# Storing x0 twice in DRAM and dealing the gathers out anew in a DLRM interaction kernel

## The chip, the cores and the metric

One core of one Trainium2 chip runs the kernel. The metric is the device time of one execution in microseconds (us); a program on one core has one such time for each run, and the median over runs is what is compared. The core's engines are TensorE (PE, matrix products), VectorE (DVE), ScalarE (ACT), GpSimd (POOL) and SyncE (SP), which here only issues DMAs. Each runs its own instruction list and waits for the others by semaphores. The core has 16 DMA engines.

## The reference

For each of 512 samples, 32 ids pick one row of 16 numbers from each of 32 tables. The stack of these rows, `x0` (32 fields x 16 dimensions), goes through three layers of pairwise products, whose sums then feed a small perceptron.

```
e = stack(tbl_0[ids[:, 0]], ..., tbl_31[ids[:, 31]])          # (512, 32, 16)
x0 = e; xk = x0; outs = []
for W in (W0, W1, W2):                                        # (32, h, 64), h = 32, 64, 64
    xk = relu(einsum('bmd,bhd,mhk->bkd', x0, xk, W))
    outs.append(sum(xk, axis=2))
z = concatenate(outs, axis=1)                                 # (512, 192)
h = maximum(concatenate([z, dense_ctx], 1) @ W_top1 + b_top1, 0)
h = maximum(h @ W_top2 + b_top2, 0)
y = h @ W_top3                                                # (512, 1), all float32
```

## The kernel before, in words

The batch is cut into 4 tiles of 128 samples, and each tile into two pairs of 8 dimensions (`PC` = 1024 columns), so there are 8 pairs, numbered p = 0 to 7; pair p belongs to tile p // 2.

For each pair and layer the products `x0 x xk` are made on DVE or POOL and contracted on PE. For layers 1 and 2 the contraction has 16 tiles of 128 rows, worked two at a time: 8 units, at positions 0 to 7. At most positions DVE multiplies (line 409, into `z`); at two or three positions of a layer, named in `POOL_AT`, POOL does (line 374, into `pz`). Layer 0 has 3 units for each pair (`l0`, line 394), all on DVE, from tiles `left` and `ring`. PE (line 595) contracts a unit as soon as it is made. ACT evacuates the finished layer out of `y_ps`: it spreads it to `x_ps` (which DVE multiplies from) and then to `xdup` (POOL's copy), both on line 482, and writes `xs` for the sums.

The other factor, x0, has to lie in the 128 partitions in a shifted, overlapping order: partition 8a+b of ring tile j of unit u holds row 2u + j + 2a + b of x0. So each tile of 128 samples is first written to a DRAM tensor, `x0_dram`, of 66 rows of 8 KB (the 32 fields twice and two more, so that shifted reads need no wrap), and read back from there. Writing it is `store_x0` on ACT's queue: two DMAs of 256 KB and one of 16 KB (lines 499 and 501). Reading it is on SP's queue: for each pair one `load_left` (line 283) and 8 `load_unit` of two DMAs each (line 289), 512 KB a DMA, into a ring of 14 slots. Ahead of the even pairs SP waits for `x0_stored`, that is for all stores of that tile (line 326), and each later load waits until its slot has been read for the last time. The units are loaded in the order 0, 2, 1, 3 to 7, and `l0` needs units 0, 2 and 1.

x0 of the first tile is put together with one-hot matrices for 13 tables and 19 gathers; tiles 1 to 3 take 32 gathers each. A gather is an indirect DMA issued by POOL (line 354). 51 of them are issued at the start, for tiles 0 and 1. The 64 of tiles 2 and 3 are dealt out by the table `GATHERS`: the key (layer, pair) says after which piece of POOL's products they are issued, the value how many. In POOL's list they stand between the products, so a product behind them waits until they are issued. Once a tile is gathered, PE transposes it (`transposes`, line 608), ACT copies it from `t_ps` to `x0t` (line 506) and issues the stores. For tiles 2 and 3 the transposes stand inside layer 2 of pairs 2 and 4, ahead of the unit at position `TRANSPOSE_AT`. For tile 1 they stand ahead of layer 2 of pair 0.

The order on every engine is written out by hand: layer 1 of pair p, layer 0 of pair p+1, layer 2 of pair p. In pair 0, layer 0 of pair 1 comes after five units of layer 2. Nothing is planned by costs.

Of the kernel before, what the change touches and what calls it, by code (L numbers as in the profile page):

```python
# [5 lines left out]
F32 = mybir.dt.float32  # L6
# [5 lines left out]
BATCH, FIELDS, DIM = 512, 32, 16  # L12
HID = 64
P = 128
TILES = BATCH // P
ROW = DIM * P
CH = 512
PC = 2 * CH
PAIRS = 2 * TILES
KT = FIELDS * HID // P  # L20
UNIT = 2
# [13 lines left out]
X0ROWS = A_STEP * 15 + B_LEFT * 7 + 1  # L35
# [30 lines left out]

GATHERS = {(2, 0): 11, (1, 1): 13, (1, 2): 14, (1, 3): 13, (1, 4): 13}
assert sum(GATHERS.values()) == 2 * FIELDS

TRANSPOSE_AT, DENSE_AT, MLP3_AT = 2, 4, 1  # L70

# [87 lines left out]
def program(nc, dense_ctx, ids, tables, w_top1, b_top1, w_top2, b_top2, w_top3, w0, w1, w2, out):  # L159
    ctx = ExitStack()  # L160
    with ctx:
# [5 lines left out]

        x0_dram = nc.dram_tensor("x0_dram", (TILES, X0ROWS, ROW), F32)
        w0_a = nc.dram_tensor("w0_a", (X0ROWS, W0_COLS, HID), F32)
# [8 lines left out]
        x0t = sb("x0t", [P, 4, P])  # L178
        left = sb("left", [P, PC])
# [69 lines left out]
        x0_stored = sem("x0_stored")  # L249
# [26 lines left out]

        STORES = 3
        block = ctx.enter_context(nc.Block())

        @block.sync  # L280
        def _(sp):
            def load_left(p):
                sp.dma_start(left[:, :], bass.AP(x0_dram, (p // 2) * X0ROWS * ROW + p % 2 * PC,
                                                 [[A_STEP * ROW, 16], [B_LEFT * ROW, 8], [1, PC]])).then_inc(left_loaded, 16)

            def load_unit(p, u):
                slot = slot_of(p, u)
                for j in range(UNIT):
                    sp.dma_start(ring[:, slot, j, :],
                                 bass.AP(x0_dram, ((p // 2) * X0ROWS + UNIT * u + j) * ROW + p % 2 * PC,  # L290
                                         [[A_STEP * ROW, 16], [B_STEP * ROW, 8], [1, PC]])).then_inc(unit_loaded[slot], 16)
# [185 lines left out]
        def _(act):  # L477
# [17 lines left out]
            def store_x0(tile):  # L495
                act.wait_ge(x0t_ready, tile + 1)
                base = tile * X0ROWS * ROW
                for row in (0, FIELDS):
                    act.dma_start(bass.AP(x0_dram, base + row * ROW, [[P, P], [8 * ROW, 4], [1, P]]), x0t[:, :, :]).then_inc(x0_stored, 16)
                rest = X0ROWS - 2 * FIELDS  # L500
                act.dma_start(bass.AP(x0_dram, base + 2 * FIELDS * ROW, [[P, rest * DIM], [1, P]]), x0t[0:rest * DIM, 0, :]).then_inc(x0_stored, 16)

# [255 lines left out]
```

## Time and profile before

| what | us |
|---|---|
| median of 3 runs | 392.48 |
| lowest and highest run | 391.6 and 393.02 |
| the profiled execution, its own time | 388.32 |
| its span, first to last instruction | 386.5 |
| PE busy | 330.6 |
| DVE busy | 304.3 |
| POOL busy | 290.3 |
| ACT busy | 99.9 |

The span is cut by what one execution did; 1.8 us of the execution's own time lie outside it. Busy times of different engines overlap. PE, DVE and POOL hand work to one another all the time, so a busy share alone does not say which of them sets the time of a stretch; what ends last there does. Line numbers are those of the kernel before. Times in rows count from the first instruction.

### The profile page before, as it was taken

The numbers are of one execution on the slowest core, as the hardware profiler recorded it, in microseconds if no ns is written. First come the engines' busy times: TensorE is split into PE (matmuls) and PEld (weight loads), VectorE is DVE, ScalarE is ACT, GpSimd is POOL, SyncE is SP. The second block draws the span as 40 slices with busy tenths as digits, with TensorE's granted clock in tenths as the row PEclk, the third lists the DMA queues.
The fourth block names the chain that finished last, engine by engine and source line by source line (L and its number), as shares of the span: only waits on it lengthen the run. The fifth ranks groups of instructions, "written<-read, shape, count | busy, mean of one in ns | idle before, by whom it ended". The sixth has DMA issues, their size and how long they took to land.

```text
span 386.5 us, 4405 instructions
## 1 busy us (share of the span) xinstructions
PE 330.6 (86%) x1722; PEld 135.9 (35%) x1722; DVE 304.3 (79%) x160; ACT 99.9 (26%) x188; POOL 290.3 (75%) x159
## 2 busy tenths in 40 slices
PE   4757074947886967999999999999999999998997
PEld 4657011212221312344334233533342335332445
DVE  6951057829997699887998999889989998995810
ACT  0001005023050280026302800660055006505102
POOL 5777787307889889988998898899709984499840
PEclk9996668976996998999999999999999999999999
DMA  6794999999979999998699999987999999600000
GB/s 153 192 282 128 244 258 258 247 246 296 328 208 240 252 245 249 249 244 214 183 271 272 270 273 272 245 225 202 251 251 253 258 261 267 167 0 1 2 0 0
DMA packets 43016, 81.69 MB, mean 211 GB/s; under 512 B 16339, under 2 KB 24800, under 8 KB 42930
## 3 DMA queue, kind: packets, MB, share of 16 engines
q1 hardware_dynamic: 24970, 75.11, 75.4%
q10 hardware_dynamic: 14346, 5.36, 5.5%
q0 software_dynamic: 3680, 0.95, 2.4%
q8 instruction: 13, 0.21, 0.3%
q14 instruction: 7, 0.06, 0.1%
HBM read 79.23 MB, written 5.35 MB: 219 GB/s over the span
## 4 chain that ended last, share of the span: by engine, by line
PE 41%; POOL 38%; issue 15%; ACT 2%; DMA 2%; DVE 1%; POOLq 0%; DVEq 0%
PE y_ps L595 35%; POOL emb L354 25%; POOL pz L374 14%; PE m_ps L665 2%; PE m_ps L656 2%; DMA emb<-in_tbl,idx 2%; PE m_ps L657 1%; PE m_ps L640 1%; DVE z L409 1%; ACT x_ps L482 1%; ACT xdup L482 0%; PE m_ps L638 0%; DVE zin L423 0%; DVE ring L427 0%; PE t_ps L608 0%
## 5 line engine op out<-in xcount | busy, mean ns | idle before, releaser
L409 DVE TENSOR_TENSOR z<-x_ps,ring 128x2048 f32<-128x2048 f32 x92 | 204.6, 2280 | 29.9 <-ACT x_ps L482 19.5
L374 POOL TENSOR_TENSOR pz<-xdup,ring 128x2048 f32<-128x2048 f32 x36 | 163.1, 4564 | 45.9 <-ACT xdup L482 39.0
L595 PE MATMUL y_ps<-z,wl 128*64 128x512 f32 x736 | 173.7, 609 | 17.6 <-DVE z L409 16.5
L354 POOL DMA_INDIRECT emb<-in_tbl,idx x115 | 126.3, 1098 | 35.8 <-issue 33.4
L595 PEld LDWEIGHTS y_ps<-z,wl 128*64 128x64 f32 x736 | 52.6, 140 | 125.5 <-issue 102.7
L595 PE MATMUL y_ps<-pz,wl 128*64 128x512 f32 x288 | 71.4, 618 | 7.9 <-POOL pz L374 7.9
L482 ACT ACTIVATE x_ps<-y_ps 64x512 f32<-64x512 f32 x64 | 36.5, 570 | 135.5 <-PE y_ps L595 134.9
L394 DVE TENSOR_TENSOR z<-left,ring 128x2048 f32<-128x2048 f32 (+1 forms) x24 | 55.7, 2362 | 20.0 <-DMA ring<-x_dram 16.8
L595 PE MATMUL y_ps<-z,w0s 128*64 128x512 f32 x160 | 39.2, 631 | 12.2 <-DVE z L394 12.2
L595 PEld LDWEIGHTS y_ps<-pz,wl 128*64 128x64 f32 x288 | 20.8, 140 | 51.4 <-issue 37.1
L482 ACT ACTIVATE xdup<-y_ps 64x512 f32<-64x512 f32 x64 | 37.9, 592 | 1.0
L423 DVE TENSOR_REDUCE zin<-xs 128x128 f32<-128x1024 f32 x12 | 23.4, 1948 | 11.8 <-ACT xs L493 11.8
L493 ACT ACTIVATE xs<-y_ps 128x512 f32<-128x512 f32 x24 | 14.3, 598 | 68.0 <-PE y_ps L595 67.6
L595 PEld LDWEIGHTS y_ps<-z,w0s 128*64 128x64 f32 x160 | 11.2, 143 | 35.5 <-issue 29.7
L438 DVE TENSOR_TENSOR ring<-x_ps,ring 125x1024 f32<-125x1024 f32 (+1 forms) x13 | 16.3, 1315 | 2.3 <-PE x_ps L683 2.3
L656 PE MATMUL m_ps<-zin,wt 128*128 128x128 f32 x72 | 11.2, 292 | 0.0
L482 ACT ACT_TABLE_LOAD x1 | 1.3, 1283 | 35.3 <-issue 35.3
L656 PEld LDWEIGHTS m_ps<-zin,wt 128*128 128x128 f32 x72 | 8.9, 190 | 3.5 <-issue 2.4
L551 ACT ACTIVATE dense_t<-m_ps 16x128 f32<-16x128 f32 x4 | 1.1, 267 | 34.9 <-PE m_ps L678 34.9
L701 PE MATMUL m_ps<-ring 125*16 125x128 f32 x128 | 6.9, 273 | 3.0 <-DVE ring L438 3.0
L608 PE MATMUL t_ps<-ident,emb 128*128 128x128 f32 x16 | 3.5, 361 | 6.1 <-DMA emb<-in_tbl,idx 6.1
L683 PE MATMUL x_ps<-ident,idsf 128*128 128x128 f32 x26 | 4.6, 358 | 4.7 <-DVE idsf L429 4.7
(44 smaller groups left out, 98.6 us busy)
## 6 DMA issues: line engine op xcount, KB each, us to landing
ring<-x_dram SPq DMA_DIRECT2D x128, 512.0 KB, 15.8
left<-x_dram SPq DMA_DIRECT2D x8, 512.0 KB, 9.6
x_dram<-x0t ACTq DMA_DIRECT2D x8, 256.0 KB, 2.5
emb<-in_tbl,idx POOLq DMA_INDIRECT x115
w_h<-in_L_rec_W ACTq DMA_DIRECT2D x2, 512.0 KB, 7.8
wl<-w_h SPq DMA_DIRECT2D x4, 256.0 KB
wt<-in_W_top SPq DMA_DIRECT2D x2, 384.0 KB
w_h<-in_L_rec_W ACTq DMA_DIRECT2D x2, 336.0 KB, 8.7
```

Source lines behind the costliest of these rows:

```text
L354: pool.indirect_dma_start(out=emb[:, tile % 2, DIM * t:DIM * (t + 1)], out_offset=None, in_=tables[t], in_offset=bass.IndirectOffsetOnAxis ...
L374: pool.tensor_tensor(out=pz[:, unit.index % PZR, :, :], in0=xdup[:, source.spread, None, :].broadcast_to([P, UNIT, PC]), in1=ring[:, slot, ...
L394: dve.tensor_tensor(out=z[:, unit.index % ZR, 0:n, :], in0=left[:, None, :].broadcast_to([P, n, PC]), in1=ring[:, slot, 0:n, :], op=ALU.mu ...
L409: dve.tensor_tensor(out=z[:, unit.index % ZR, :, :], in0=x_ps[:, source.spread, None, :].broadcast_to([P, UNIT, PC]), in1=ring[:, slot, :, ...
L423: dve.tensor_reduce(out=zin[:, layer, :], in_=xs[:, layer:ODD + 1:ODD - layer, :].rearrange("p h (d b) -> p b h d", b=P), op=ALU.add, axis ...
L438: dve.tensor_tensor(out=onehot[t], in0=ids_ps[0:HP, None, P * at:P * (at + 1)].broadcast_to([HP, c, P]), in1=row_f[:, k, 0:c, None].broadc ...
L482: op = act.activation(dst[HID * half:HID * (half + 1), place, CH * c:CH * (c + 1)], y_ps[HID * c:HID * (c + 1), bank, :], ACT.Relu)
L493: act.activation(xs[:, ODD if p % 2 else layer, :], y_ps[:, job.bank, :], ACT.Relu).then_inc(xs_ready, 1)
L595: op = pe.matmul(y_ps[HID * c:HID * (c + 1), bank, :], weights, products[:, CH * c:CH * (c + 1)], start=start, stop=stop)
L656: pe.matmul(m_ps[:, m, :], wt1[:, lay, cols], zin[:, lay, :], start=lay == 0, stop=False)
L665: op = pe.matmul(m_ps[:, m, :], wt2[:, t, P * m:P * (m + 1)], h1[:, t, :], start=t == 0, stop=t == M1 - 1)
L701: op = pe.matmul(hot_ps[upper][row:row + width, q, :], rows, onehot[t][:, c, :], start=c == 0, stop=c == hot_c[t] - 1)
```

## The change

There are two DRAM tensors for x0 instead of one. ACT stores each tile of 128 samples into both, with six DMAs instead of three, and SP waits for all six. The first ring tile of every unit (j = 0) is read from copy 0, the second (j = 1) from copy 1, `left` from copy 0. What is read, and the number and size of the loads, stay.

The 64 gathers of tiles 2 and 3 are dealt out as 8 after layer 1 of pair 0, 2 after its layer 2, and 14, 14, 14, 12 after layer 1 of pairs 1 to 4 (before: 11 after layer 2 of pair 0, and 13, 14, 13, 13). POOL makes no product in layer 1 of pair 0, so the first 8 follow the 51 gathers of the start directly.

The transposes of tiles 2 and 3 stand ahead of position 5 of layer 2, before it was position 2.

```
-GATHERS = {(2, 0): 11, (1, 1): 13, (1, 2): 14, (1, 3): 13, (1, 4): 13}
+GATHERS = {(1, 0): 8, (2, 0): 2, (1, 1): 14, (1, 2): 14, (1, 3): 14, (1, 4): 12}
-TRANSPOSE_AT, DENSE_AT, MLP3_AT = 2, 4, 1
+TRANSPOSE_AT, DENSE_AT, MLP3_AT = 5, 4, 1
...
-        x0_dram = nc.dram_tensor("x0_dram", (TILES, X0ROWS, ROW), F32)
+        x0_dram = [nc.dram_tensor(f"x0_dram{n}", (TILES, X0ROWS, ROW), F32) for n in range(2)]
...
-        STORES = 3
+        STORES = 6
...
-                sp.dma_start(left[:, :], bass.AP(x0_dram, (p // 2) * X0ROWS * ROW + p % 2 * PC,
+                sp.dma_start(left[:, :], bass.AP(x0_dram[0], (p // 2) * X0ROWS * ROW + p % 2 * PC,
...
-                                 bass.AP(x0_dram, ((p // 2) * X0ROWS + UNIT * u + j) * ROW + p % 2 * PC,
+                                 bass.AP(x0_dram[j], ((p // 2) * X0ROWS + UNIT * u + j) * ROW + p % 2 * PC,
...
-                base = tile * X0ROWS * ROW
-                for row in (0, FIELDS):
-                    act.dma_start(bass.AP(x0_dram, base + row * ROW, [[P, P], [8 * ROW, 4], [1, P]]), x0t[:, :, :]).then_inc(x0_stored, 16)
-                rest = X0ROWS - 2 * FIELDS
-                act.dma_start(bass.AP(x0_dram, base + 2 * FIELDS * ROW, [[P, rest * DIM], [1, P]]), x0t[0:rest * DIM, 0, :]).then_inc(x0_stored, 16)
+                base, rest = tile * X0ROWS * ROW, X0ROWS - 2 * FIELDS
+                for copy in x0_dram:
+                    for row in (0, FIELDS):
+                        act.dma_start(bass.AP(copy, base + row * ROW, [[P, P], [8 * ROW, 4], [1, P]]), x0t[:, :, :]).then_inc(x0_stored, 16)
+                    act.dma_start(bass.AP(copy, base + 2 * FIELDS * ROW, [[P, rest * DIM], [1, P]]), x0t[0:rest * DIM, 0, :]).then_inc(x0_stored, 16)
```

POOL's list from the gathers of the start to layer 1 of pair 2, before (`emb<-in_tbl,idx` is a gather, `pz<-xdup,ring` a product):

```order
L354 DMA emb<-in_tbl,idx 128x16 x51
L374 TENSOR_TENSOR pz<-xdup,ring 128x2048 x2
L354 DMA emb<-in_tbl,idx 128x16 x11
L374 TENSOR_TENSOR pz<-xdup,ring 128x2048 x2
L354 DMA emb<-in_tbl,idx 128x16 x13
```

The same now; the source has one more line above these, so each line number is one higher:

```order
L355 DMA emb<-in_tbl,idx 128x16 x59
L375 TENSOR_TENSOR pz<-xdup,ring 128x2048 x2
L355 DMA emb<-in_tbl,idx 128x16 x2
L375 TENSOR_TENSOR pz<-xdup,ring 128x2048 x2
L355 DMA emb<-in_tbl,idx 128x16 x14
```

Nine gathers left the place between the products of layer 2 of pair 0 and those of layer 1 of pair 1; eight stand ahead of both, and one behind.

PE's list at layer 2 of pair 2, before (`t_ps<-ident,emb` are the transposes of tile 2, `y_ps<-z,w0s` is layer 0 of pair 3, four instructions are one unit):

```order
L595 MATMUL y_ps<-z,w0s 64x512 x10
L595 MATMUL y_ps<-z,wl 64x512 x8
L608 MATMUL t_ps<-ident,emb 128x128 x4
L595 MATMUL y_ps<-z,wl 64x512 x4
L595 MATMUL y_ps<-pz,wl 64x512 x4
L595 MATMUL y_ps<-z,wl 64x512 x8
L595 MATMUL y_ps<-pz,wl 64x512 x4
```

The same now:

```order
L596 MATMUL y_ps<-z,w0s 64x512 x10
L596 MATMUL y_ps<-z,wl 64x512 x12
L596 MATMUL y_ps<-pz,wl 64x512 x4
L596 MATMUL y_ps<-z,wl 64x512 x4
L609 MATMUL t_ps<-ident,emb 128x128 x4
L596 MATMUL y_ps<-z,wl 64x512 x4
L596 MATMUL y_ps<-pz,wl 64x512 x4
```

The transposes moved behind three more units (positions 2, 3 and 4). With them move the copy and the stores of ACT, and the loads of SP that wait for the stores.

## Rows read from the trace of the kernel before

**Rows 1.** The page: busy time of the engines, chain by engine.

```profile
PE 330.6 (86%) x1722; PEld 135.9 (35%) x1722; DVE 304.3 (79%) x160; ACT 99.9 (26%) x188; POOL 290.3 (75%) x159
PE 41%; POOL 38%; issue 15%; ACT 2%; DMA 2%; DVE 1%; POOLq 0%; DVEq 0%
```

**Rows 2.** Stretches: length, busy time of each engine, PEclk, DMA share, GB/s.

```profile
49.00:57.00 8.00, 6.37 (x16) 1.53 (x16) 4.33 (x3) 0.00 (x0) 6.78 (x5) 0.59 1.04 260
57.00:80.00 23.00, 15.38 (x60) 4.41 (x60) 16.13 (x9) 5.24 (x9) 11.24 (x12) 0.93 1.04 244
87.00:107.00 20.00, 16.40 (x66) 5.25 (x68) 20.00 (x9) 4.67 (x9) 16.35 (x7) 0.85 1.05 312
160.00:340.00 180.00, 178.37 (x868) 68.06 (x866) 168.93 (x78) 60.81 (x116) 142.90 (x63) 1.00 0.95 241
```

**Rows 3.** Timeline, ACT and SP: stores and first load of tile 0.

```profile
33.63 0.96 ACTq L499 DMA_DIRECT2D x_dram<-x0t  x2
34.62 0.61 ACTq L501 DMA_DIRECT2D x_dram<-x0t  x1
37.16 0.55 SPq L283 DMA_DIRECT2D left<-x_dram  x1
```

**Rows 4.** Timeline, DVE, pair 0; in brackets the idle time before and its releaser.

```profile
47.55 2.29 DVE L394 TENSOR_TENSOR z<-left,ring 128x2048 f32<-128x2048 f32 x1 [13.15 <-DMA ring<-x_dram]
60.55 15.61 DVE L409 TENSOR_TENSOR z<-x_ps,ring 128x2048 f32<-128x2048 f32 x7 [3.53 <-ACT x_ps L482]
79.46 2.29 DVE L409 TENSOR_TENSOR z<-x_ps,ring 128x2048 f32<-128x2048 f32 x1 [3.30 <-DMA ring<-x_dram]
```

**Rows 5.** Timeline, POOL, 89 to 143 us.

```profile
89.29 9.03 POOL L374 TENSOR_TENSOR pz<-xdup,ring 128x2048 f32<-128x2048 f32 x2 [17.70 <-ACT xdup L482]
114.79 9.01 POOL L374 TENSOR_TENSOR pz<-xdup,ring 128x2048 f32<-128x2048 f32 x2
142.93 18.14 POOL L374 TENSOR_TENSOR pz<-xdup,ring 128x2048 f32<-128x2048 f32 x4
```

**Rows 6.** POOL's gathers 123.9 to 142.9 us, grouped by line: count, busy, mean, idle.

```profile
L354 POOL DMA_INDIRECT emb<-in_tbl,idx x13 | 15.3, 1177 | 3.8 <-issue 3.8
```

**Rows 7.** Timeline, ACT and PE, 107 to 151 us.

```profile
107.91 2.40 ACT L482 ACTIVATE xdup<-y_ps 64x512 f32<-64x512 f32 x4
119.37 3.68 PE L595 MATMUL y_ps<-pz,wl 128*64 128x512 f32 x8 [4.51 <-POOL pz L374]
147.54 3.48 PE L595 MATMUL y_ps<-pz,wl 128*64 128x512 f32 x8 [2.13 <-POOL pz L374]
```

**Rows 8.** DMA issues, tile 1's last store (91.31 us): count, KB, us to landing.

```profile
x_dram<-x0t ACTq DMA_DIRECT2D x1, 16.0 KB, 19.2
```

**Rows 9.** Timeline, SP and DVE, pair 2.

```profile
110.55 0.51 SPq L283 DMA_DIRECT2D left<-x_dram  x1
130.88 1.22 DVE L394 TENSOR_TENSOR z<-left,ring 128x1024 f32<-128x1024 f32 x1 [0.98 <-PE y_ps L595]
```

**Rows 10.** The chain in order of time: start, us, what (8 records are one unit).

```profile
185.35 17.32 PE y_ps L595 x80
```

**Rows 11.** Timeline, PE: tile 2's and tile 3's transposes.

```profile
184.69 0.66 PE L608 MATMUL t_ps<-ident,emb 128*128 128x128 f32 x4
258.92 0.66 PE L608 MATMUL t_ps<-ident,emb 128*128 128x128 f32 x4 [0.70 <-DMA emb<-in_tbl,idx]
```

**Rows 12.** Timeline, tiles 2 and 3: ACT's copy, DVE.

```profile
186.64 0.59 ACT L506 ACTIVATE x0t<-t_ps 128x512 f32<-128x512 f32 x1
204.95 5.61 DVE L394 TENSOR_TENSOR z<-left,ring 128x2048 f32<-128x2048 f32 x3
212.29 4.49 DVE L409 TENSOR_TENSOR z<-x_ps,ring 128x2048 f32<-128x2048 f32 x2 [1.73 <-ACT x_ps L482]
276.21 9.16 DVE L394 TENSOR_TENSOR z<-left,ring 128x2048 f32<-128x2048 f32 x3
```

**Rows 13.** DMA issues: pair 4's last load that `l0` needs (issued 194.75 us).

```profile
ring<-x_dram SPq DMA_DIRECT2D x1, 512.0 KB, 14.0
```

## The prediction

> **What bounds the kernel now.** I read the page first: PE is busy 86% of the span, DVE 79%, POOL 75%, and the chain that ended last runs over PE for 41% and POOL for 38% [rows 1]. So PE does not bind everywhere. The timeline of each engine says where it does. From 160 to 340 us PE is busy for 178.37 of 180 us at a granted clock of 1.00 [rows 2]; before that it waits again and again. Its last wait ahead of that stretch ends at 147.54 [rows 7]. Whatever is gained or lost ahead of that passes to the end nearly whole, and behind it counts only what opens a new gap in PE.
>
> Ahead of 147 us there are two bounds. From 37.16 to 79.46 us it is the loads of pair 0: DVE waits 13.15 us for the first unit and 3.30 us for the last one [rows 4], while the DMA engines are full (share 1.04) and move only 244 to 260 GB/s [rows 2]. From 89.29 us it is POOL: it sits idle for 17.70 us until ACT's `xdup` [rows 5], then makes two products, issues 11 gathers, makes two products, issues 13 gathers. PE waits 4.51 us for the product that begins at 114.79, and 2.13 us for the one that begins at 142.93 [rows 5, 7].
>
> **The change part by part**
>
> *Gathers.* The 8 that move ahead of layer 2 of pair 0 fall into the 17.70 us of idle time [rows 5] and cost nothing: a gather and the gap behind it take (15.3 + 3.8) / 13 = 1.47 us where other traffic disturbs them [rows 6], so 8 take at most 11.8 us. If that cover were gone they would cost those 11.8 us. Two gathers are left ahead of layer 1 of pair 1. Its product then waits for `xdup`, ready at 107.91 + 2.40 = 110.31 us [rows 7], and no longer for the gathers, which held it until 114.79 [rows 5]: 4.48 us earlier, and PE's wait of 4.51 us is gone. Behind it 14 gathers stand instead of 13, +1.47 us. The product at 142.93, on which PE's full stretch hangs, comes 4.48 - 1.47 = 3.0 us earlier. The extra gather of pair 3 (+1.47 us) lies ahead of products that have this lead, and the one less in pair 4 gives it back: nothing.
>
> *Three more stores for each tile.* For tile 0, ACT issues three stores in 0.96 + 0.61 = 1.57 us [rows 3], and SP's first load follows the last landing. Three more put that load 1.6 us later, and all of pair 0 hangs on it: +1.6 us. For tile 1 the stores land 19.2 us after issue, since the load queue is full beside them [rows 8]. SP's next load is at 110.55, when they have landed [rows 9]. Twice the bytes: the extra half megabyte needs 1.5 to 2 us of all DMA engines at any of the rates of rows 2, and at worst as long as the last store waited, 19.2 us. I take +2 us and the shift of what precedes. DVE's third `l0` product of pair 2, at 130.88 [rows 9], is then fed at about 129, within the 3 us that POOL still takes to its own product: no cost on top.
>
> The Trainium skill, DMA: Bandwidth & Descriptors, section Queues, rings and completion order, says that a DMA engine takes turns between queues packet by packet. The 19.2 us of a 16 KB store beside a full load queue agrees with that.
>
> *Two copies to read from.* This is the term that decides, and no row shows it. All loads read the same 66 rows, each partition the same rows as its neighbours, and two DMAs that follow each other read nearly the same ones. Whether it is this overlap that holds them to 244 to 260 GB/s the trace does not tell. It does show that the same loads can do better: from 87 to 107 us, when loads and stores mix, the engines move 312 GB/s at the same share [rows 2]. So the bounds are: no gain (250 GB/s, the mean of 260 and 244), and 312 GB/s. A loss is possible too, if two copies share less; I bound it by the same distance downward. I take 285 GB/s, the middle of 260 and 312, a factor of 250 / 285 = 0.88. Pair 0: the first unit came 10.4 us after the first load (37.16 to 47.55), the last one 31.9 us after that [rows 3, 4]. The 31.9 us shrink by 12%, 3.8 us, and of the 10.4 us about half are transfer, 0.6 us: -4.4 us. With the 1.6 us of the stores the last unit comes 2.8 us earlier, at 76.7, and DVE has done its seven others at 60.55 + 15.61 = 76.2 [rows 4]. So -2.8 us net of the stores.
>
> The Trainium skill, same page, section Bandwidth, gives 341 GB/s for 1 MB and 425 GB/s for 16 MB. No run here shows such a rate for x0. By 341 GB/s the loads of pair 0 would end an estimated 8.2 us earlier, and the whole time would be 2 to 5 us less than forecast.
>
> *Transposes three units later.* PE spends 17.32 / 10 = 1.73 us on a unit at full clock [rows 10], so they come 5.2 us later. For tile 2, ACT was not free at 184.69 + 0.66 [rows 11]; it copied at 186.64 [rows 12]. Now PE is done at 190.5 and ACT is free: the copy comes 4.1 us later, the stores take 1.5 us more, together 5.6 us. The load that feeds the third `l0` product of pair 4 landed at 194.75 + 14.0 = 208.75 [rows 13], and that product ran at 209.35, the last of the three that begin at 204.95 [rows 12]. The slack is 0.6 us. With the faster pace (0.7 us back, since this stretch ran quicker already) it lands at 213.65 relative to PE's stream and ends at 214.9. DVE's next product, at 212.29 [rows 12], is 2.6 us late, and PE after it: +2.6 us. For tile 3 PE's wait of 0.70 us for the gathers goes [rows 11], -0.7 us. Its loads have more slack: DVE's three `l0` products of pair 6 take 9.16 us, where those of pair 4 take 5.61 [rows 12], so one is held up by something else for 3.5 us. That and some 1.5 us of faster pace cover the delay of 5.4 us but for fractions: nothing.
>
> *Sum.* -3.0 - 2.8 + 2.6 - 0.7 = -3.9 us on the profiled execution's 388.32, so 384.4. The median of the runs stands 4.2 us above the profiled one; the same shift gives **388.6 us**.
>
> **The rivals**
>
> *A, the pace stays* (250 GB/s). This is the one on the slower side. For it speaks that inside one DMA the overlap of rows is not touched, and that a second tensor has the same row pitch. Pair 0 is then 1.6 us later. Pair 2's loads start some 6 us later at the old pace, so DVE ends `l0` of pair 2 about 5 us later and the 3.0 us of POOL are eaten: 0 at 147.54. Tile 2 costs 3.3 us, since nothing comes back, tile 3 costs 1.2 (5.4 less the 3.5 us and some slack as in tile 2), and the 0.7 us go: +3.8 us, 396.3. It decides for any pace below some 262 GB/s. The Trainium skill, DMA: Bandwidth & Descriptors, section Latency and other measured facts, says that a large power-of-two row pitch slows copies, and suspects the channels of the memory. Both copies have the 8 KB pitch of the one before; by that rule the pace would stay.
>
> *C, the pace reaches 312 GB/s everywhere.* Pair 0's last unit comes earlier than DVE can use; the chain moves by what `l0` gains, -4.5 us in all. With -3.0, -0.7 and tile 2 hidden, -8.2 us: 384.3. For it speaks the row of 87 to 107 us; against it, that this stretch mixes in stores.
>
> *M, a small gain* of about 5% (262 GB/s): the shifts cancel, 392.5 within 1.2 us.
>
> *D, the pace falls* by 8%: pair 0 +4.8 us, tiles 2 and 3 each 1.4 us worse than in A, some +9 us, 401.5. Nothing in the rows speaks for it.
>
> **How the numbers follow.** The forecast has 0.30, C 0.22, A 0.30, M 0.12, D 0.06. A range of 383 to 397 us leaves out D and the ends of C. The forecast's own range is 386 to 391. Faster by over 0.3% (1.2 us, about what a measurement of this kernel can tell from no change): forecast and C, 0.52. Within it: M, 0.12. Slower: A and D, 0.36.
>
> **What would show it.** The GB/s of the stretch 57 to 80 us decides between the cases: 285 for the forecast, 250 for A, 312 for C. DVE's wait of 3.30 us ahead of its last product of pair 0's layer 1 should be near zero. POOL should issue 59 gathers in a row up to some 82 us, and its product of layer 1 of pair 1 should wait for `xdup` and not follow a gather; PE's 4.51 us ahead of it should be gone. DVE should show a wait for a DMA of x0 ahead of the third `l0` product of pair 4, of 2 to 4 us. PE's wait ahead of tile 3's transposes should be gone. The prediction fails if the pace does not change, or if the late transposes open a larger gap than 2.6 us in tile 2 or any in tile 3.

## The result: 2.7% slower, and the profile after

The median is 401.15 us over 10 runs (398.73 to 407.88), against 392.75 us of the kernel before over as many: a ratio of 1.027, interval 1.021 to 1.033. Measured again on another chip beside three of the experiments, it was 399.42 against 392.18 us, 1.015 (1.009 to 1.021). Slower both times, where 388.6 us was forecast, and both times beyond the end of the range, 397 us. Ratios here and below compare undisturbed runs only, which are 2 of 12 for the kernel with unwaited stores, 3 of 12 for gathers with late transposes and 5 of 12 for late transposes alone, so a ratio can differ from the quotient of the two medians.

The profiled execution took 403.63 us, with a span of 401.8 us: 15.3 us more than the one of before. All rows of after have line numbers higher by one. The page of after (busy times; the loads' queue with packets, MB and its share of 16 engines' span; the chain by engine; DVE's group for layer 0 with what it waited for; the loads with KB and median us to landing):

```profile
PE 341.0 (85%) x1722; PEld 138.8 (35%) x1722; DVE 302.8 (75%) x160; ACT 100.1 (25%) x188; POOL 294.9 (73%) x159
...
q1 hardware_dynamic: 24970, 75.11, 76.4%
...
PE 37%; DMA 24%; DVE 11%; issue 9%; POOL 8%; SPq 5%; ACTq 3%; ACT 3%; DVEq 0%
...
L395 DVE TENSOR_TENSOR z<-left,ring 128x2048 f32<-128x2048 f32 (+1 forms) x24 | 54.3, 2279 | 49.6 <-DMA ring<-x_dram 41.0
...
ring<-x_dram SPq DMA_DIRECT2D x128, 512.0 KB, 18.5
```

The chain turned over: POOL had 38% of it and has 8% [rows 1], DMA had 2% and has 24%. DVE's waits for loads in layer 0 add up to 41.0 us (before: 16.8). The stretches of after:

```profile
49.00:57.00 8.00, 5.80 (x14) 1.53 (x16) 4.38 (x3) 0.00 (x0) 6.98 (x4) 0.52 1.05 255
57.00:80.00 23.00, 16.18 (x64) 4.49 (x60) 17.02 (x9) 5.25 (x9) 16.59 (x17) 0.93 1.05 251
87.00:107.00 20.00, 17.86 (x68) 5.75 (x70) 20.00 (x9) 3.87 (x8) 13.75 (x4) 0.83 1.06 287
160.00:340.00 180.00, 167.95 (x794) 63.03 (x792) 153.71 (x71) 54.76 (x103) 136.83 (x61) 0.97 1.00 238
```

The stretch that should have moved 285 GB/s moves 251. From 160 to 340 us, where PE had 1.6 us of idle time [rows 2], it has 12.05, and the DMA engines' share rose from 0.95 to 1.00 at no more GB/s: the load stream is now full there.

Where it went, in order of time. SP and ACT (start, us, instruction), one row for each start of a tile's loads, and tile 1's last stores:

```profile
38.67 0.55 SPq L284 DMA_DIRECT2D left<-x_dram  x1
...
91.09 7.44 ACTq L501 DMA_DIRECT2D x_dram<-x0t  x2
98.56 6.99 ACTq L502 DMA_DIRECT2D x_dram<-x0t  x1
...
117.22 0.51 SPq L284 DMA_DIRECT2D left<-x_dram  x1
198.03 0.52 SPq L284 DMA_DIRECT2D left<-x_dram  x1
279.51 0.51 SPq L284 DMA_DIRECT2D left<-x_dram  x1
```

DVE, POOL and PE of after:

```profile
79.36 2.29 DVE L410 TENSOR_TENSOR z<-x_ps,ring 128x2048 f32<-128x2048 f32 x1 [2.08 <-DMA ring<-x_dram]
135.52 1.23 DVE L395 TENSOR_TENSOR z<-left,ring 128x1024 f32<-128x1024 f32 x1 [1.81 <-DMA ring<-x_dram]
209.77 2.29 DVE L395 TENSOR_TENSOR z<-left,ring 128x2048 f32<-128x2048 f32 x1 [5.29 <-DMA ring<-x_dram]
218.71 1.22 DVE L395 TENSOR_TENSOR z<-left,ring 128x1024 f32<-128x1024 f32 x1 [2.19 <-DMA ring<-x_dram]
298.61 2.75 DVE L395 TENSOR_TENSOR z<-left,ring 128x1024 f32<-128x1024 f32 x1 [3.21 <-DMA ring<-x_dram]
...
110.42 9.08 POOL L375 TENSOR_TENSOR pz<-xdup,ring 128x2048 f32<-128x2048 f32 x2 [7.71 <-ACT xdup L483]
140.09 9.03 POOL L375 TENSOR_TENSOR pz<-xdup,ring 128x2048 f32<-128x2048 f32 x2
...
115.03 1.94 PE L596 MATMUL y_ps<-pz,wl 128*64 128x512 f32 x8 [0.36 <-POOL pz L375]
129.09 3.68 PE L596 MATMUL y_ps<-z,w0s 128*64 128x512 f32 x8 [3.18 <-DVE z L395]
301.41 1.08 PE L596 MATMUL y_ps<-z,w0s 128*64 128x512 f32 x4 [4.02 <-DVE z L395]
```

Layer 0 of pairs 2, 4 and 6 is now made load by load. And the chain of waits of after, in order of time (start, us, what), three cuts:

```profile
91.62 6.91 ACTq L501
98.56 18.64 DMA x_dram<-x0t
121.09 14.40 DMA ring<-x_dram
...
200.51 13.69 DMA ring<-x_dram
...
283.29 15.29 DMA ring<-x_dram
```

Each tile goes the same way: the stores of the tile, then the loads that wait for them, then layer 0.

The profile of the second measurement has a span of 395.6 us, 6.2 us less than this one. Its stretch from 160 to 340 us:

```profile
160.00:340.00 180.00, 170.15 (x822) 64.47 (x820) 158.66 (x74) 57.66 (x111) 141.34 (x61) 1.00 1.00 245
```

PE is idle for 9.85 us there, nearly as long as in the first profile, but its granted clock stays at 1.00.

### The profile page after: what moved, and what is told of

Its sections match the earlier page's. It is cut to its first block, busy times and chain, and to the rows that moved or that the text cites. A ratio compares the mean times of both kernels' runs of the same rounds, so it can differ in the third digit from the quotient of the medians.

```text
span 401.8 us, 4417 instructions
## 1 busy us (share of the span) xinstructions
PE 341.0 (85%) x1722; PEld 138.8 (35%) x1722; DVE 302.8 (75%) x160; ACT 100.1 (25%) x188; POOL 294.9 (73%) x159
## 3 DMA queue, kind: packets, MB, share of 16 engines
q1 hardware_dynamic: 24970, 75.11, 76.4%
## 4 chain that ended last, share of the span: by engine, by line
PE 37%; DMA 24%; DVE 11%; issue 9%; POOL 8%; SPq 5%; ACTq 3%; ACT 3%; DVEq 0%
PE y_ps L596 30%; DMA ring<-x_dram 18%; DVE z L410 9%; DMA x_dram<-x0t 5%; SPq L290 4%; POOL emb L355 4%; POOL pz L375 4%; PE m_ps L657 3%; ACTq L501 3%; PE m_ps L658 1%; DMA emb<-in_tbl,idx 1%; ACT x_ps L483 1%; PE m_ps L666 1%; DVE zin L424 1%; ACT xdup L483 1%
## 5 line engine op out<-in xcount | busy, mean ns | idle before, releaser
L596 PE MATMUL y_ps<-z,wl 128*64 128x512 f32 x736 | 177.5, 620 | 20.0 <-DVE z L410 19.6
L355 POOL DMA_INDIRECT emb<-in_tbl,idx x115 | 129.9, 1129 | 37.1 <-issue 34.6
L395 DVE TENSOR_TENSOR z<-left,ring 128x2048 f32<-128x2048 f32 (+1 forms) x24 | 54.3, 2279 | 49.6 <-DMA ring<-x_dram 41.0
L596 PE MATMUL y_ps<-pz,wl 128*64 128x512 f32 x288 | 68.2, 594 | 2.2 <-POOL pz L375 2.2
L596 PE MATMUL y_ps<-z,w0s 128*64 128x512 f32 x160 | 46.1, 712 | 23.5 <-DVE z L395 23.4
L702 PE MATMUL m_ps<-ring 125*16 125x128 f32 x128 | 8.2, 340 | 2.2 <-DVE ring L439 2.2
L603 PE MATMUL x_ps<-ident 128*128 128x128 f32 x56 | 8.6, 326 | 0.0
L603 PEld LDWEIGHTS x_ps<-ident 128*128 128x128 f32 x56 | 8.5, 243 | 0.0
## 6 DMA issues: line engine op xcount, KB each, us to landing
left<-x_dram SPq DMA_DIRECT2D x8, 512.0 KB, 10.4
```

What stands on the lines that cost most here:

```text
L355: pool.indirect_dma_start(out=emb[:, tile % 2, DIM * t:DIM * (t + 1)], out_offset=None, in_=tables[t], in_offset=bass.IndirectOffsetOnAxis ...
L395: dve.tensor_tensor(out=z[:, unit.index % ZR, 0:n, :], in0=left[:, None, :].broadcast_to([P, n, PC]), in1=ring[:, slot, 0:n, :], op=ALU.mu ...
L596: op = pe.matmul(y_ps[HID * c:HID * (c + 1), bank, :], weights, products[:, CH * c:CH * (c + 1)], start=start, stop=stop)
L603: pe.matmul(x_ps[:, 0, P * q:P * (q + 1)], ident[:, :], ident[:, :], start=True, stop=True)
```

## The experiments

Two questions: which part of the change costs, and why the pace of the loads did not rise.

### The parts one by one

**The gathers alone** (old stores, loads and transposes).

```diff
-GATHERS = {(2, 0): 11, (1, 1): 13, (1, 2): 14, (1, 3): 13, (1, 4): 13}
+GATHERS = {(1, 0): 8, (2, 0): 2, (1, 1): 14, (1, 2): 14, (1, 3): 14, (1, 4): 12}
```

> The kernel before with the new gather table alone. The recorded prediction: PE's wait of 4.5 us ahead of 119 us gone, -3.0 us in all. Rival: DVE or the loads of pair 2 take its place at 130 us, and less than 1 us is gained.

0.990 (0.985 to 0.995), 388.74 us: faster. Timeline of POOL and ACT in this kernel, and the same instruction of ACT, the copy of tile 1, in before:

```profile
107.68 9.09 POOL L374 TENSOR_TENSOR pz<-xdup,ring 128x2048 f32<-128x2048 f32 x2 [6.90 <-ACT xdup L482]
137.02 13.49 POOL L374 TENSOR_TENSOR pz<-xdup,ring 128x2048 f32<-128x2048 f32 x3
...
87.00 0.59 ACT L506 ACTIVATE x0t<-t_ps 128x512 f32<-128x512 f32 x1
```

```profile
89.72 0.59 ACT L506 ACTIVATE x0t<-t_ps 128x512 f32<-128x512 f32 x1
```

The product before PE's full stretch stands at 137.02, 5.9 us earlier than in before's profile [rows 5]. Of these, 2.7 us are there at the copy of tile 1 already, before the gathers can act; the other 3.2 us are what the prediction gave them (3.0). The 8 gathers lie in the old idle time, and nothing else was moved. Of the kernels here that compute the reference this one has the lowest median.

**The transposes alone.**

```diff
-TRANSPOSE_AT, DENSE_AT, MLP3_AT = 2, 4, 1
+TRANSPOSE_AT, DENSE_AT, MLP3_AT = 5, 4, 1
```

> The kernel before with the transposes of tiles 2 and 3 ahead of position 5 instead of 2, one copy, old gathers. Theory 1: first loads of pairs 4 and 6 some 4 us later, DVE waits for ring ahead of the layer 0 products of pairs 4 and 6; +2 to +4 us. Theory 2: the slack hides it, within 1 us, since the reads keep their pace.

1.001 (0.995 to 1.007): no cost that shows. This is weak evidence, since the median of all 12 runs is 396.61 us, beside 392.86 us of before: a cost of up to 1% isn't excluded.

**The two copies alone**, stored and read, and then **the stores alone**: six stores, for all of which SP waits, but everything read from copy 0.

```diff
-                                 bass.AP(x0_dram[j], ...
+                                 bass.AP(x0_dram[0], ...
```

> The kernel before with the two copies alone: six stores, second ring tile of a unit read from copy 1; gathers and transposes as before. Theory 1 (the waits for x0 cost, not the reads): SP's first load of pair 2 at about 116 us instead of 110.5, read pace of 118 to 143 us near 247 GB/s; in all +3 us. Theory 2 (reading from two copies is slower in itself): the same and 238 to 245 GB/s from 222 to 330 us where before has 262 to 268; +6 us or more.

> Six stores into two copies, but both ring tiles read from copy 0. Both theories: the same late first loads as with two copies. Theory 1: the time of the run with the copies, +3 us over before. Theory 2: 3 us or more below the run with the copies, with the read pace of before (262 to 268 GB/s from 222 to 330 us).

1.019 (1.009 to 1.028) with the reads split and 1.016 (1.007 to 1.025) without. Reading from two copies changed nothing that can be told (an effect below 1% would not show); storing twice is the cost. Theory 1 has the kind of loss right and its size too small, 3 us for some 7. Theory 2 is weakened, not refuted: with and without the split the loads move 246 and 242 GB/s from 222 to 250 us, but 251 and 272 from 300 to 330. Timeline of SP and DVE with the stores alone:

```profile
118.69 0.51 SPq L284 DMA_DIRECT2D left<-x_dram  x1
...
136.28 1.22 DVE L395 TENSOR_TENSOR z<-left,ring 128x1024 f32<-128x1024 f32 x1 [1.88 <-DMA ring<-x_dram]
216.34 1.23 DVE L395 TENSOR_TENSOR z<-left,ring 128x1024 f32<-128x1024 f32 x1 [2.19 <-DMA ring<-x_dram]
```

Both products of layer 0 wait for loads as they do in after, with the old gathers and the old transposes. The same row of SP with both copies read:

```profile
110.85 0.51 SPq L284 DMA_DIRECT2D left<-x_dram  x1
```

Theory 1 had it at about 116. This execution took 393.69 us, the shortest of its six, and its pair 2 starts as early as in before: what the longer stores cost at one tile differs from profile to profile.

### The parts in pairs

The three parts multiply to 1.009, the whole stood at 1.027, and so some 7 us were missing.

> The change without the gathers: two copies and the transposes at position 5, the gathers dealt out as before. The three parts alone gave 1.0187 (copies), 0.9898 (gathers) and 1.0009 (transposes), in sum 0.998 x 1.019 or about 1.009; the whole gave 1.027. Some 7 us are missing. Theory I: the late transposes and the three more stores use up the same slack ahead of pairs 4 and 6, which each alone still finds. Then this kernel stands at 1.030 to 1.038 (the whole plus the 4 us that the gathers gave), DVE waits for a DMA of x0 ahead of pair 4's and pair 6's first products, and PE has two gaps of 6 to 8 us in all there. Theory J: the extra loss is the gathers' gain, which late loads of pair 2 eat up. Then the copies and the transposes simply add, 1.019 to 1.022, and the whole is this kernel without the gathers' gain.

> The changed kernel with the transposes back at position 2: two copies and the new gathers. Theory I (copies and late transposes collide): the gathers' gain stays, 1.0187 x 0.9898 = 1.008, within 0.004, and the windows 222 to 340 us show no gap in PE over 3 us. Theory J (late loads of pair 2 eat the gathers' gain): 1.019 to 1.024, PE's product of POOL at about 147.5 us as before, and DVE's products of layer 0 of pair 2 end after 135 us, as in the changed kernel.

> One copy, three stores; the new gathers and the transposes at position 5: the change without its copies. Theory I and J both put it at the product of the two parts, 0.9898 x 1.0009 = 0.991, within 0.004. Rival: gathers and late transposes collide (the 14 gathers of pair 3 then end late for tile 3, or the new lead of PE makes the loads of pairs 4 and 6 late), then 0.997 to 1.005, with DVE waiting over 5 us for DMAs of x0 ahead of pair 4 or 6.

Copies with late transposes: 1.016 (1.009 to 1.023). The whole with the transposes back at position 2: 1.015 (1.007 to 1.022). Gathers with late transposes, one copy: 0.992 (0.985 to 1.000). Theory I falls with the first: late transposes and six stores do not add up to 1.030. The second lies between what theory I (1.008) and J (1.019) expected, and its interval takes in both. The third is as both expected; the median of its 12 runs is 395.64 us, beside 392.80 us of before, so it says little on late transposes. The whole was then run again:

> The changed kernel once more, on the chip on which the other three of this call run. In the first measurement it stood at 1.0268, while two copies with late transposes gave 1.0159, and two copies with the new gathers 1.0148, each within 0.008. Theory J (the gathers' gain of 1.0% is gone as soon as pair 2's loads are late, and late transposes then cost what they cost with three stores): 1.016 to 1.022. Theory I2 (all three together open a further gap at pairs 4 and 6): 1.024 to 1.030 again, with PE's waits for DVE's layer 0 products ahead of pairs 4 and 6 over 6 us in all in the profile.

1.015 (1.009 to 1.021), and so the missing 7 us were in good part a matter of that first measurement. Theory I2 falls with it: PE's waits for layer 0 of pairs 4 and 6 are 2.65 us in all in this profile (0.90, 1.32 and 0.43), where the first profile has 7.35 us. Of the 6.2 us between the two spans some 5.4 us are an estimate of what the clock of the stretch above took, 1.00 against 0.97 over 180 us. Why it fell in the one execution and not in the other is not shown. Put in order, the kernels make two groups:

| loads wait for | gathers | transposes | ratio |
|---|---|---|---|
| 3 stores | new | 2 | 0.990 |
| 3 stores | new | 5 | 0.992 |
| 3 stores | old | 5 | 1.001 |
| 6 stores | old | 2 | 1.016, 1.019 |
| 6 stores | old | 5 | 1.016 |
| 6 stores | new | 2 | 1.015 |
| 6 stores | new | 5 (the change) | 1.027, 1.015 |

With three stores the new gathers gain 1%. With six no gain of theirs is to be seen, as theory J said: POOL is early (110.42 and 140.09 above), but DVE gets its loads for layer 0 of pair 2 late, and PE waits for DVE.

### The wait or the traffic

Six stores, all reads from copy 0, and the loads wait for copy 0's three stores alone.

```diff
-        STORES = 6
+        STORES = 3
...
-                for copy in x0_dram:
+                for copy, stored in zip(x0_dram, (x0_stored, x0_copied)):
...
+                if p == PAIRS - 1:
+                    sp.wait_ge(x0_copied, 16 * STORES * TILES)
```

> Both copies are stored, in six DMAs, and all is read from the first copy; the loads wait for the three stores of the first copy alone (those of the second have a semaphore of their own, for which the next copy into the same tile waits, and the last pair's loads). Gathers and transposes as before. With the wait for all six it was 1.016. Theory W (the wait: the loads of each even pair start later): most of the loss goes, 1.000 to 1.005, and the load of left ahead of pair 2 is issued at about 111 us and not at 118. Theory B (the traffic: half a megabyte more for each tile in 512-byte pieces beside the loads, and ACT held by six issues): the loss stays, 1.012 or more, and the stretch 87 to 140 us moves fewer GB/s than before.

0.991 (0.983 to 1.000), where theory W had 1.000 to 1.005 and theory B 1.012 or more. SP's load of `left` for pair 2 in this kernel, and the stretch from 87 to 140 us in before and here:

```profile
112.94 0.52 SPq L285 DMA_DIRECT2D left<-x_dram  x1
```

```profile
87.00:140.00 53.00, 43.72 (x179) 13.81 (x181) 47.06 (x22) 16.67 (x30) 44.29 (x26) 0.88 0.99 263
87.00:140.00 53.00, 43.24 (x179) 13.45 (x181) 47.47 (x22) 17.07 (x31) 44.14 (x25) 0.94 1.04 273
```

What DVE waited for loads in layer 0, in before, with the stores alone and here (us in total, times, longest):

```profile
DVE z L394 <- DMA ring<-x_dram: 16.8, 3, 13.1
DVE z L395 <- DMA ring<-x_dram: 40.2, 13, 16.0
DVE z L398 <- DMA ring<-x_dram: 26.4, 8, 14.4
```

Theory B falls: every byte is still written, ACT's issues are as long (7.41 us for two stores and 7.43 us for one), and the stretch moves more GB/s than before and not fewer. A large part of the cost is the wait. That all of it is, is not shown: the median of all 12 runs is 394.89 us, 0.7% above the 392.18 us of before, where the stores alone stand 1.4% above theirs (398.51 and 392.86), and some of DVE's waits are left. Nor is it claimed that this kernel is faster than before.

### Why the loads stay at 250 GB/s

In each of the next kernels only the source addresses of the ring loads differ from before (in one, `left`'s too, and in one the size of a load), so the values are not the reference's.

> The kernel before, but each of the 512 KB ring loads reads one stretch of 512 KB: partition k reads the k-th piece of 4 KB, so no two partitions read the same bytes (in the kernel before 128 partitions read pieces of 38 rows). Values are other than the reference's; counts, sizes, stores and waits are those of before. Theory S (the sharing of rows, or the memory channels behind it, holds the loads to 244 to 260 GB/s, as the forecast's term assumed): the stretch 57 to 80 us moves 285 GB/s or more, the last unit of pair 0 comes 3 us or more earlier, and the ratio is 0.985 to 0.992. Theory E (the source does not matter; the DMA engines' own work on a 4 KB piece does): 245 to 255 GB/s there, ratio 0.997 to 1.003.

```diff
-                                 bass.AP(x0_dram, ((p // 2) * X0ROWS + UNIT * u + j) * ROW + p % 2 * PC,
-                                         [[A_STEP * ROW, 16], [B_STEP * ROW, 8], [1, PC]])).then_inc(unit_loaded[slot], 16)
+                                 bass.AP(x0_dram, (p // 2) * X0ROWS * ROW + j * 2 * ROW,
+                                         [[8 * PC, 16], [PC, 8], [1, PC]])).then_inc(unit_loaded[slot], 16)
```

Each pair in the brackets is a stride and a count. The new list is written with two strides too, 16 by 8, but they join without a gap, so that it can be told as one unbroken run.

0.966 (0.962 to 0.970), 378.82 us. The stretches 49 to 57 and 57 to 80 us of this kernel, and from its page the loads' queue (packets, MB, share of the span):

```profile
49.00:57.00 8.00, 4.12 (x18) 1.20 (x14) 3.08 (x3) 3.77 (x7) 6.17 (x7) 0.93 1.03 418
57.00:80.00 23.00, 17.63 (x69) 5.88 (x69) 18.61 (x10) 6.14 (x12) 10.35 (x11) 0.85 1.04 341
```

```profile
q1 hardware_dynamic: 24970, 75.11, 54.3%
```

The same 24970 packets and 75.11 MB as in before, where that queue had 75.4%, now take 54.3% of the span: 204 us of 16 engines and not 291. So there was a pace to be gained, and it lies in the source addresses. Theory E falls, and theory S names too small a gain (0.985). In the second stretch the gain is smaller, 341 against 244 GB/s [rows 2]. Which property of the addresses it is, eight more kernels tell, first six:

> The kernel before, but the ring and left loads step by 7.5 KB and not by 8 KB from row to row (the stores are unchanged, so values are other than the reference's; each piece is still 4 KB, counts and sizes stay). The Trainium skill, DMA: Bandwidth & Descriptors, section Latency and other measured facts, suspects large power-of-two pitches. Theory R (the pitch of 8 KB holds the loads): 57 to 80 us moves 285 GB/s or more, ratio 0.985 to 0.992. Theory E (the DMA engines' own work on a 4 KB piece): 245 to 255 GB/s, ratio 0.997 to 1.003. A third way: pieces that no longer start on a 4 KB boundary cost more, then under 240 GB/s and 1.005 to 1.015.

> As the kernel with contiguous loads, but the 128 pieces of a 512 KB ring load are taken in another order: partition 8a+b reads piece a + 16b of the same 512 KB, so that successive partitions read 64 KB apart. No piece is read twice in a load; values are other than the reference's. Contiguous loads gave 418 GB/s from 49 to 57 us and 0.966. Theory Sh (what holds the loads of the kernel before is that several partitions read the same rows at nearly the same time): this one is fast as well, 380 GB/s or more in that stretch, ratio 0.962 to 0.972. Theory Q (what counts is that one load reads one stretch from front to end): it falls back to 245 to 300 GB/s, ratio 0.985 to 1.005.

> The kernel before with each ring load reading its 128 pieces from 38 rows of 4 KB that lie directly behind one another (152 KB), in place of 38 half rows at a pitch of 8 KB. The sharing is that of before: up to four partitions read the same piece. Values are other than the reference's. Theory Sh (sharing holds the loads): as before, 240 to 265 GB/s from 49 to 80 us, ratio 0.995 to 1.005. Theory Q (the gaps of 4 KB between the pieces, not the sharing): 350 GB/s or more from 49 to 57 us, ratio 0.962 to 0.98.

> As the kernel with dense shared pieces, but each group of eight partitions starts 16 KB behind the last one and not 8 KB: partition 8a+b reads piece 4a+b. A piece is then read by at most two partitions in place of four. Values are other than the reference's. So far: one stretch of 512 KB 418 GB/s (49 to 57 us); no sharing but 64 KB apart 245; sharing of four with runs of 32 KB 238. Theory F (the whole source must be one unbroken stretch): 235 to 260 GB/s, ratio 0.995 to 1.005. Theory SR (runs of 32 KB are enough, but each further reader of a piece costs): clearly between, 290 to 380 GB/s, ratio 0.97 to 0.99.

> The same with partition 8a+b reading piece 7a+b: runs of 32 KB, and only one piece in eight is read by two partitions. Theory F (the whole source must be one unbroken stretch): 235 to 260 GB/s from 49 to 57 us, ratio 0.995 to 1.005. Theory SR (runs of 32 KB are enough, but each further reader of a piece costs): 380 GB/s or more, ratio 0.962 to 0.975.

> The kernel before with one load of 1 MB for a unit in place of two of 512 KB: each partition reads 8 KB in one piece (a whole row of x0, rows shared as before), half as many loads, the same bytes. Values are other than the reference's. Theory N (the cost is one of each piece that doesn't follow on the last one, so half as many pieces halve it): 300 to 380 GB/s from 49 to 57 us, ratio 0.97 to 0.985. Theory L (a limit on bytes from shared rows): 235 to 265 GB/s, ratio 0.995 to 1.01, with the units of pair 0 landing in the same rhythm of 4.2 us.

| source of a ring load | GB/s, 49 to 57 us | ratio |
|---|---|---|
| before: 38 rows shared, 8 KB pitch | 260 | 1 |
| pitch 7.5 KB | 242 | 1.009 |
| no sharing, pieces 64 KB apart | 245 | 0.996 |
| shared by four, no gaps | 238 | 1.004 |
| shared by two, runs of 32 KB | 238 | 1.010 |
| hardly shared, runs of 32 KB | 247 | 1.010 |
| pieces of 8 KB, half as many loads | 225 | 1.065 |
| unbroken | 418 | 0.966 |

Neither the pitch (theory R), nor the sharing of rows (theories S, Sh, SR), nor the gaps (theory Q of the dense pieces), nor the number of pieces (N) is it; that the source must be unbroken (theory F, and Q of the pieces in another order) still stands here. The kernel with 8 KB pieces is even slower. A unit of it can only be used when its one load of 1 MB has landed, but that this is the reason is not shown. All the slow ones still had one thing in common: their source is told by two strides, 16 by 8. The last pair takes that apart from the unbroken source.

One stride, every piece broken off:

```diff
+                                 bass.AP(x0_dram, (p // 2) * X0ROWS * ROW + j * ROW,
+                                         [[PC + 8, P], [1, PC]])).then_inc(unit_loaded[slot], 16)
```

Two strides, nearly unbroken:

```diff
+                                 bass.AP(x0_dram, (p // 2) * X0ROWS * ROW + j * ROW,
+                                         [[8 * PC + 16, 16], [PC, 8], [1, PC]])).then_inc(unit_loaded[slot], 16)
```

> As the kernel with contiguous loads, but each piece starts 32 bytes behind the end of the last: partition k reads the 4 KB at k x 4128 bytes. So no source piece joins the next one, yet the 128 pieces are still told to the DMA by one stride. Values are other than the reference's. All slow loads so far had their source told by two strides, 16 by 8. The Trainium skill, DMA: Bandwidth & Descriptors, section The descriptor swizzle, says that a load of 128 partitions normally gives each DMA engine eight partitions of one port of SBUF, and that other shapes are split in another way. Theory P (two strides make the DMA give each engine eight neighbouring partitions, so that engines collide at the ports of SBUF): this one is fast, 380 GB/s or more from 49 to 57 us, ratio 0.962 to 0.975. Theory U (only an unbroken source is fast): 235 to 260 GB/s, ratio 0.995 to 1.01.

> The counterpart: the source is unbroken but for a gap of 64 bytes behind each eight pieces, so it has to be told by two strides, 16 by 8. No byte is read twice in a load. Values are other than the reference's. Theory P (the two strides): slow, 235 to 265 GB/s from 49 to 57 us, ratio 0.995 to 1.01, though fifteen small gaps are all that parts it from the contiguous loads. Theory U in the form that each break costs: 15 breaks in place of 127, so at least as fast as the kernel with one stride, near 400 GB/s, ratio 0.962 to 0.975.

0.964 (0.954 to 0.975) and 0.999 (0.993 to 1.004). The same stretch and the same row of the page, with one stride:

```profile
49.00:57.00 8.00, 5.15 (x16) 1.36 (x13) 2.09 (x3) 2.75 (x5) 6.17 (x7) 0.79 1.03 417
```

```profile
q1 hardware_dynamic: 24970, 75.11, 53.9%
```

and with two:

```profile
49.00:57.00 8.00, 6.01 (x14) 1.62 (x16) 3.87 (x3) 0.00 (x0) 6.78 (x5) 0.50 1.04 248
```

```profile
q1 hardware_dynamic: 24970, 75.11, 76.3%
```

417 against 248 GB/s, with 127 breaks in the fast one and 15 in the slow one. Theory U falls. In both kernels partition k reads a piece close to k x 4 KB, so the addresses hardly differ, and the shape of the address list decides: shown. Whether it is the second stride as such or the outer count of 16 in place of 128, no run separates. Why the shape does it is not shown either, since no row tells which DMA engine writes which partition. Measured are 291 against 204 us, 1.43 times, over the whole run, and 417 against 248 GB/s, 1.7 times, in the stretch of 49 to 57 us. That fits and proves nothing.

## Why the prediction was wrong, point by point

*The read pace, the step that failed.* The prediction took 285 GB/s from a range of 260 to 312, for -4.4 us in pair 0, and said that this term decides. By its own rival A, the forecast without that pace, it was worth 7.7 us in all (+3.8 in place of -3.9). Measured were 255 and 251 GB/s, and the last unit of pair 0 starts at 79.36 us, before at 79.46 [rows 4]. Its reasoning was that sharing of rows might hold the loads. The runs showed that the loads stay as slow without any sharing (245 GB/s), that the address list told by two strides holds them (248 against 417 GB/s), which the change left as it was, and that the split of the reads changed nothing (1.019 against 1.016). The upper bound was no bound on x0's loads either: 312 GB/s was read from a stretch in which stores and gathers run beside the loads. The same stretch moves 261 to 366 GB/s in the profiles of other kernels whose loads are slow, so one reading of it bounds nothing.

*The stores of tile 0.* +1.6 us forecast, SP's first load at 38.67 and not at 37.16 [rows 3]: +1.5 us. Right.

*The stores of tile 1, mis-sized.* +2 us forecast and no cost on top. SP went on at 117.22 and not at 110.55 [rows 9], +6.7 us. The extra bytes were priced by the pace of all DMA engines (and a little low: 528 KB at 244 to 312 GB/s are 1.7 to 2.2 us). What was missed is the issue. The fifth and the sixth store held ACT for 6.91 and 6.99 us (91.62 in the chain, 98.56 on ACT), where the first four took some 0.5 us each. So the last store was issued at 98.56 and not at 91.31, 7.25 us later, and landed 18.64 us after its issue began, about as one did before (19.2 [rows 8]). The third product of layer 0 of pair 2, for which the prediction had its data at about 129, starts at 135.52 and not at 130.88 [rows 9]: 4.6 us late, more than the gathers' 3 us.

*The gathers.* -3.0 us forecast. Alone they gave -1.0%, some 4 us. In the whole they did on POOL what was said (110.42 after `xdup`, 140.09 and not 142.93, PE's 4.51 us gone [rows 5, 7]), but what PE waits for there is now DVE (129.09, 3.18 us). Right as a mechanism, its gain taken by the step above.

*Tile 2, mis-sized.* +2.6 us forecast: 5.6 us later loads, 0.6 us of slack, 0.7 us back. SP's row for tile 2 in the timeline of the kernel before:

```profile
190.39 0.51 SPq L283 DMA_DIRECT2D left<-x_dram  x1
```

After, it is 198.03: +7.6 us, though PE was by then 0.5 us ahead of before. The same unit of PE, before and after:

```profile
161.30 1.89 PE L595 MATMUL y_ps<-pz,wl 128*64 128x512 f32 x8
```

```profile
160.76 1.89 PE L596 MATMUL y_ps<-pz,wl 128*64 128x512 f32 x8
```

The copy came 4.2 us later as forecast (186.64 [rows 12] to 190.87). The rest is the stores, 3.4 us in place of 1.5: from the copy's end to the load are 3.2 us before and 6.6 after. The third product starts 9.4 us later (218.71; before 209.35 by [rows 12]), where the forecast had 4.3 us. Its data, too, took longer and not 0.7 us less: issued at 203.03, 5.0 us behind that tile's first load, it landed 15.7 us later, together 20.7 us; before they were 18.4 us (190.39 to 208.75 [rows 13]).

*Tile 3, failed.* 0 and -0.7 us forecast, because 3.5 us of slack were read out of DVE's 9.16 us [rows 12]. PE's 0.70 us went, but DVE waits three times and PE 4.02 us. In before, DVE and POOL, then the load that the third product needs, issue and landing:

```profile
276.21 5.83 DVE L394 TENSOR_TENSOR z<-left,ring 128x2048 f32<-128x2048 f32 x1
281.96 3.41 DVE L394 TENSOR_TENSOR z<-left,ring 128x2048 f32<-128x2048 f32 x2
275.36 4.53 POOL L374 TENSOR_TENSOR pz<-xdup,ring 128x2048 f32<-128x2048 f32 x1 [2.31 <-PE y_ps L595]
267.69 0.60 SPq L289 DMA_DIRECT2D ring<-x_dram  x1
ring<-x_dram SPq DMA_DIRECT2D x1, 512.0 KB, 13.4
```

The slack was there. The first of the three products took 5.83 us, not 2.29, beside POOL's product, which ran until 279.89; the third started at 284.2 (the end of the last two, 285.37, less its own 1.2), 3.1 us behind its data (267.69 + 13.4 = 281.1). What was too small is the delay. The loads start at 279.51, 8.7 us behind the transposes at 270.85 (before 4.9: 258.92 to 263.86), so to the 5.2 us of the later position come 3.8 us up to the first load, where the prediction had 5.4 us in all and took 1.5 us off for a faster pace. In after the third product is the one beside a product of POOL (from 295.76), and takes 2.75 us at 298.61 where it takes 1.22 us at 218.71.

*The sum.* PE enters the stretch from 160 us 0.5 us ahead of before, and has 10.4 us more of idle time up to 340 us (12.05 less 1.63). The granted clock of that stretch is 0.97 and not 1.00 [rows 2], and 3% of 180 us are 5.4 us. 10.4 + 5.4 - 0.5 = 15.3 us, the difference of the spans. The forecast had -5.8 us ahead of that stretch and +1.9 us in it, so 19.2 us are missing in this profile: 5.3 us ahead of it, 8.5 us of idle time in it, 5.4 us of clock. The 5.4 us are an estimate from the mean clock, and were priced nowhere in the prediction. They do not come each time: the second profile has 9.85 us of idle time there at a clock of 1.00.

*The rivals.* A's mechanism is what happened: the pace stays, pair 2's late loads eat the gathers' gain, tiles 2 and 3 pass their delay on. It priced +3.8 us; the two measurements gave +2.7% and +1.5%, 10.5 and 5.9 us, since its prices took over the store terms that were too small. The pitch of 8 KB, named beside it, is not what holds the loads: at 7.5 KB they are as slow (242 GB/s). D's 401.5 us lies beside the measured 401.15, but by chance: the pace did not fall by 8% in pair 0. C and M fall.

## What to carry to other kernels

When a second copy, or any further store, stands ahead of a wait, price the wait by what the last store needs beside full DMA engines, its issue too. Then ask which load the next engine is waiting for; a gain elsewhere that runs up against that load is none. And to learn why loads are slow, compare the busy share of their queue with that of the same bytes from another address list. Here a list with one stride in place of 16 by 8 was worth some 3.5%, over three times what the gathers gave, in kernels that read other values than the reference's. A layout that lets this kernel read its shifted rows by one stride was not found or tried: row 2a + b is not one stride in partition 8a + b.

## What the runs showed of the hardware

- Loads of 512 KB to 128 partitions in 4 KB pieces, several in flight, moved 417 and 418 GB/s from 49 to 57 us where their source was one stride or unbroken, and 238 to 260 GB/s where it was told by two strides, 16 by 8, in all seven such lists tried. Over the whole run their queue took 204 against 291 us of 16 engines for the same packets.
- A DMA issue can hold its engine for 6.9 us: the fifth and the sixth store of a tile on ACT, at 91.62 and 98.56, beside full DMA engines (share 1.06). Stores at 33 to 36 us took about half a microsecond each.
- A product of DVE beside one of POOL took 5.83 us in place of 2.29 (276.21), and 2.75 in place of 1.22 (298.61).
- The loads' queue took 291 us of 16 engines in before and 307 us in after (76.4% of 401.8), for the same packets. Why is not shown.
